# One order per engine, banks by table, own buffers, and full 128-row third chunks in a fused token, mixer and expert block

### What does this kernel compute?

```
feat = conv 2x2, stride 2, 4 channels          -> 144 tokens of 64 per image
Q, K, V = feat W + b ; h = softmax(Q K^T / 8) V Wo + bo
h = concat(h, txt)                             -> 272 tokens
x = layernorm(h)
value = x Wvp ; c = cos(base_phases), s = sin(base_phases)
pos = (cumsum(value c) c + cumsum(value s) s) / sqrt(position)
key = pi tanh(tanh(x Wk1) Wk2) ; query = pi tanh(tanh(x Wq1) Wq2)     (32 phases)
content[t] = sum over s <= t of (cos(key_s - query_t) summed over phases) (x Wvc)_s / sqrt(32 position)
gates = softmax(relu(x Wg1) Wg2) ; combined = gates0 pos + gates1 content
h = h + x + layernorm(combined; g, b) Wo + bo
z = layernorm(h) ; top-2 of 8 experts by z Wg, weights by softmax of the two
h = h + sum over experts of weight * (gelu(z W1 + b1) W2 + b2)
```

### Which lines change?

- **An order for each engine.** `PLAN` becomes five lists, one for PE, DVE, ACT, POOL and SP. The two work pieces ahead of the list become stages in it: `base` (reduction, sine and cosine of the base phases) and `taps` (the convolution of the second half).
- **Banks by table.** `BANKS` names the PSUM bank of each stage and index.
- **Own buffers.** `feat`, `qs`, `ks` (3 slots each), `y`, `cum`, `probs`, `probs_t`, `mem` and `scaled` no longer share memory; waits that kept the later user off the earlier one's buffer go, waits for ring slots come. The second layer norm's transposes count on their own semaphores (`xt2_mm`, `xt2_sb`).
- **Work moved from DVE to ACT.** k's eviction, and the second half of the softmax's transposed copy: one ACT copy of 576 columns in place of 288 on each engine.
- **Third chunk.** It now spans the last 128 keys (144 to 271), so that it overlaps the second; the mask's third block is zero for keys that the second chunk has covered. `content`, `memory` and `recall` use 128 keys in all three chunks, and DVE evicts `content` and `memory` in one instruction each, not two. The mask comes in three DMAs, not one.
- **Expert weights.** One transpose of 128x64 for a group in place of one for each window; `rows_of` is written by one DMA for each window.

```diff
+CHUNK = [(0, 0), (128, 128), (L - 128, 256)]
...
+PLAN = {
+    "pe": order("""
+qkv:0 qkv:1 scores:0 scores:1 qkv:2 qkv:3 probs_t:0 probs_t:1 scores:2 scores:3 qkv:4 mix:0 mix:1 probs_t:2
...
+            for stage, i in PLAN["sp"]:
+                if stage == "wide":
+                    n = 128 * GW[i]
+                    sp.wait_ge(S["wt_sb"], i + 1)
+                    for w in range(GW[i]):
+                        sp.dma_start(rows_of[i][:, 128 * w:128 * w + 128], wt[16 * w:16 * w + 16, i % 2, :])\
+                            .then_inc(S["rows_out"], 16)
...
+                    act.activation(ks[:, i % 3, :], ps[:, bank("qkv", i, 1), 256:256 + SI], ACT.Identity, bias=col("bk")).then_inc(S["k_sb"], 1)
...
-                    act.activation(probs_t[0:SC, i % 2, 1, :], ps[0:SC, 3 + 2 * (i % 2), 0:2 * SI], ACT.Copy)\
-                        .then_inc(S["pt_a"], 1)
+                    act.activation(probs_t[0:SC, i % 2, :, :], ps[0:SC, b0:b0 + 2, 0:2 * SI], ACT.Copy)\
+                        .then_inc(S["pt_sb"], 1)
...
-                elif stage == "probs_t":
-                    dve.wait_ge(S["pt_mm"], i + 1)
-                    dve.tensor_copy(probs_t[0:SC, i % 2, 0, :], ps[0:SC, 2 + 2 * (i % 2), 0:2 * SI])\
-                        .then_inc(S["pt_v"], 1)
...
-                    dve.tensor_tensor(blocks(vc[:, i, 0:256]), blocks(ps[:, 1, 0:256]), over(row("bvc"), 4), ALU.add)
-                    dve.tensor_tensor(blocks(vc[0:tail, i, 256:384]), blocks(ps[0:tail, 1, 256:384]),
-                                      row("bvc")[0:tail, :].unsqueeze(1).to_broadcast([tail, 2, 64]), ALU.add)\
+                    dve.tensor_tensor(blocks(vc[:, i, :]), blocks(ps[:, bank("content", i), 0:384]), over(row("bvc"), 6), ALU.add)\
                         .then_inc(S["vc_sb"], 1)
...
-                    dve.tensor_tensor(mem[:, i % 2, :, 0:full], ps[:, b0:b0 + 2, 0:full],
-                                      over(mask[:, 0:full], 2), ALU.mult)
-                    dve.tensor_tensor(mem[0:tail, i % 2, :, full:MEND], ps[0:tail, b0:b0 + 2, full:MEND],
-                                      mask[0:tail, full:MEND].unsqueeze(1).to_broadcast([tail, 2, tail]), ALU.mult)\
+                    dve.tensor_tensor(mem[:, i % 2, :, :], ps[:, b0:b0 + 2, 0:MEND], over(mask[:, :], 2), ALU.mult)\
                         .then_inc(S["mem_sb"], 1)
...
-                    for k, (m, size) in enumerate(MCH):
+                    for k, (m, q) in enumerate(CHUNK):
                         for h in range(2):
                             r = slice(64 * h, 64 * h + 64)
-                            ins = pe.matmul(ps[0:size, MEM_BANK[i] + h, MOFF[k]:MOFF[k] + L - m],
-                                            trig[r, 0, L * i + m:L * i + m + size], trig[r, 1, L * i + m:L * i + L],
+                            ins = pe.matmul(ps[:, bank("memory", i) + h, MOFF[k]:MOFF[k] + L - q],
+                                            trig[r, 0, L * i + m:L * i + m + 128], trig[r, 1, L * i + q:L * i + L],
                                             start=True, stop=True)
...
-                    for w in range(GW[i]):
-                        ins = pe.transpose(ps[0:16, 6, 128 * w:128 * w + 128], wsp[:, w, :], ident[:, :])
-                    ins.then_inc(S["wt_mm"], 1)
+                    pe.transpose(ps[0:64, bank("weights_t", i), 0:128], wsp[:, :, :].rearrange("p w k -> p (w k)"), ident[:, :])\
+                        .then_inc(S["wt_mm"], 1)
```

More of the change, by code:

```diff
@@ L93 @@
-combine:0 content:3 trig:2 memory:2 memory:3 ln2_stats:0 trig:3 ln1_stats:4 hidden:4 phase_abs:4 ln2_norm:0
-streams:4 recall:2 xn_t:3 values:4 phases:4 ln1_norm:4 phase_abs:5 bias_t:0 hidden:5 content:4 phases:5 norm_s:0
-trig:4 hidden:6 attn_out:0 ln3_stats:0 values:5 mix_gate:2 xn_t:4 content:5 phases:6 gate_z:2 hidden:7
-ln3_norm:0 streams:5 recall:3 gate_t:2 xn2_t:0 memory:4 route:0 gate_z:3 trig:5 expert:0 memory:5 gate_p:1
-route_t:0 mix_gate:3 expert:1 recall:4 phase_abs:6 phases:7 content:6 phase_abs:7 weights_t:0 values:6 streams:6
@@ L98 @@
-gate_t:3 recall:5 combine:1 ln2_stats:1 expert:2 gate_p:2 expert_out:0 expert_out:1 expert:3 ln2_norm:1
-combine:2 streams:7 values:7 content:7 expert_out:2 trig:6 norm_s:1 memory:6 attn_out:1 ln3_stats:1 gate_z:4
-trig:7 mix_gate:4 expert:4 expert_out:3 ln2_stats:2 expert:5 expert_out:4 expert:6 gate_p:3 expert_out:5
-expert_out:6 ln3_norm:1 ln2_norm:2 expert:7 memory:7 gate_t:4 xn2_t:1 recall:6 route:1 expert_out:7 norm_s:2
-route_t:1 expert:8 attn_out:2 recall:7 weights_t:1 ln3_stats:2 expert:9 ln3_norm:2 expert_out:8 gate_p:4
@@ new lines @@
+mix:6 xn_t:1 content:0 values:1 tok_out:4 tok_out:5 probs_t:7 h0_t:2 tok_out:6 hidden:1 hidden:2 mix:7 phases:1
+values:2 content:1 mix_gate:1 tok_out:7 memory:0 memory:1 recall:0 bias_t:0 h0_t:3 xn_t:2 recall:1 values:3
+combine:0 hidden:3 phases:2 content:2 hidden:4 phases:3 mix_gate:2 h0_t:4 content:3 phases:4 norm_s:0 xn_t:3
+memory:2 memory:3 attn_out:0 recall:2 hidden:5 hidden:6 recall:3 values:4 combine:1 phases:5 phases:6 xn2_t:0
+content:4 expert:0 route:0 mix_gate:3 expert:1 expert_out:0 memory:4 norm_s:1 xn_t:4 content:5 values:5
@@ L1003, in _ @@
                     pe.wait_ge(S["gelu"], 2 * i + 2)
[L1004 removed]
+                    take(bank("expert_out", i), "scaled_sb", i + 1)
                     if i == 0:
```

463 lines of the change are left out of this document (269 added, 194 removed).

### What did one profiled run look like?

One profiled execution on the slowest core, in us unless ns is written; L12 is line 12 of the kernel. 1 busy time (PEld: TensorE's weight loads), 2 busy tenths in 40 slices (PEclk: granted clock), 3 DMA queues, 4 the chain that ended last, 5 costly groups with the idle time before them and its releaser, 6 DMA issues.

```text
span 262.2 us, 4569 instructions
## 1 busy us (share of the span) xinstructions
PE 240.2 (92%) x1523; PEld 127.5 (49%) x1523; DVE 180.9 (69%) x558; ACT 155.2 (59%) x285; POOL 98.1 (37%) x87
## 2 busy tenths in 40 slices
PE   7678988889589799989999999999999999999993
PEld 5466776466345575454464433443334333434551
DVE  2798897999997998999788298955318613622223
ACT  2976775895637795376447454464654745465660
POOL 2200056336843530537813115865225232153332
PEclk9999997999959999999999999999999999999998
DMA  7740000000000000530000750014901039200502
GB/s 219 210 175 5 0 2 0 2 0 0 4 0 0 4 0 4 157 87 2 0 1 8 186 135 0 2 30 108 217 3 38 4 94 229 45 0 5 160 0 63
DMA packets 12358, 14.41 MB, mean 55 GB/s; under 512 B 6096, under 2 KB 9984, under 8 KB 12208
## 3 DMA queue, kind: packets, MB, share of 16 engines
q1 hardware_dynamic: 11760, 13.66, 20.3%
q10 hardware_dynamic: 576, 0.47, 0.7%
HBM read 12.87 MB, written 1.25 MB: 54 GB/s over the span
## 4 chain that ended last, share of the span: by engine, by line
PE 62%; DVE 24%; issue 6%; ACT 3%; POOL 2%; DMA 2%; POOLq 0%; DVEq 0%
PE ps L996 24%; PE ps L1009 22%; DVE arena L538 3%; DVE stat L557 2%; PE ps L929 2%; DVE trig L671 2%; DVE early L661 2%; DMA phase<-in_phase 2%; ACT early_p L422 2%; PE ps L963 1%; PE ps L918 1%; PE ps L955 1%; PE ps L858 1%; POOL rstd L356 1%; DVE xn L576 1%
## 5 line engine op out<-in xcount | busy, mean ns | idle before, releaser
L504 ACT ACTIVATE arena<-ps,cols 128x1024 f32<-128x1024 f32 (+2 forms) x80 | 74.6, 982 | 50.6 <-PE ps L996 30.6
L996 PE MATMUL ps<-xt,w 64*128 64x512 f32 (+2 forms) x320 | 70.0, 554 | 0.2
L386 POOL TENSOR_TENSOR acc<-acc,vs 128x512 f32<-128x512 f32 (+2 forms) x35 | 39.0, 1113 | 71.8 <-DVE vs L759 71.2
L1009 PE MATMUL ps<-arena,w 128*64 128x512 f32 (+2 forms) x320 | 65.0, 538 | 0.0
L759 DVE SCALAR_TENSOR_TENSOR vs<-ps,b_col,wide 128x512 f32<-128x512 f32 (+2 forms) x35 | 23.2, 666 | 34.6 <-PE ps L1009 33.6
L996 PEld LDWEIGHTS ps<-xt,w 64*128 64x128 f32 x320 | 27.5, 185 | 32.1 <-issue 22.9
L356 POOL TENSOR_TENSOR rstd<-vare,minus_half 128x8 f32<-128x8 f32 (+2 forms) x15 | 26.2, 1746 | 44.4 <-DVE vare L566 44.4
L1009 PEld LDWEIGHTS ps<-arena,w 128*64 128x64 f32 x320 | 20.2, 136 | 38.6 <-issue 35.2
L374 POOL TENSOR_TENSOR early<-early,turn_n 128x544 f32<-128x544 f32 x8 | 11.6, 1452 | 30.9 <-DVE early L665 30.9
L422 ACT ACTIVATE early_p<-ps,negmax 72x144 f32<-72x144 f32 x32 | 11.6, 372 | 3.6 <-DVE negmax L602 3.4
L759 DVE SCALAR_TENSOR_TENSOR acc<-ps,b_col,wide 128x512 f32<-128x512 f32 (+2 forms) x5 | 3.4, 670 | 13.7 <-DMA wide<-rows_of 10.2
(11 more groups left out here) (138 smaller groups left out, 392.9 us busy)
## 6 DMA issues: line engine op xcount, KB each, us to landing
wide<-rows_of SPq DMA_DIRECT2D x24, 256.0 KB, 5.9
wide<-rows_of SPq DMA_DIRECT2D x8, 192.0 KB, 4.4
w<-in_w SPq DMA_DIRECT2D x1, 1024.0 KB, 5.3
wide<-rows_of SPq DMA_DIRECT2D x8, 128.0 KB, 3.1
out<-res SPq DMA_DIRECT2D x6, 128.0 KB, 2.1
h0s<-in_txt SPq DMA_DIRECT2D x1, 512.0 KB, 7.2
w<-in_w SPq DMA_DIRECT2D x1, 512.0 KB, 6.1
arena<-in_x_a SPq DMA_DIRECT2D x1, 288.0 KB, 4.4
```

Source lines behind the costliest of these rows:

```text
L386: pool.tensor_tensor(acc[:, g % 2, 0:128 * GW[g]], acc[:, g % 2, 0:128 * GW[g]], scaled[:, i % 2, 0:128 * GW[g]], ALU.add).then_inc(S["acc ...
L504: act.activation(hidden_e[:, k % 4, 0:2 * n].rearrange("p (h t) -> p h t", h=2), ps[:, 2 * j:2 * j + 2, 0:n], ACT.Gelu, bias=col("b1", 2 * ...
L996: ins = pe.matmul(ps[:, 2 * j + h, 0:n], w1[r, c:c + 128], xt[r, GC[g]:GC[g] + n], start=True, stop=True)
L1009: ins = pe.matmul(ps[64 * h:64 * h + 64, OUT_BANK[i % 2], 0:n], w2[:, 2 * (i % E) + j, :], hidden_e[:, (2 * i + j) % 4, n * h:n * h + n], ...
```

### How fast was the old version?

| | us |
|---|---|
| runs, median (lowest to highest) | 265.88 (263.69 to 266.16) |
| profiled execution, its own time | 263.95 |
| span of its trace, first to last instruction | 262.2 |
| PE busy | 240.2 |
| DVE busy | 180.9 |
| ACT busy | 155.2 |
| POOL busy | 98.1 |

### Faster or slower?

Change in run time: -2.6%.

The changed kernel took 257.55 us (median of four runs, 256.52 to 264.03) against 264.78 for the kernel before, timed beside it; the ratio is 0.974, 95% interval 0.967 to 0.980. It is faster, by 2.6%. Ratios here, and in all that follows, leave out executions of either kernel that lie more than 1.5% above its fastest; medians take in all of them. A later repeat gave 0.978 (0.972 to 0.983).

The account below looks back on a forecast made before the run. DVE was taken to set the pace before the first expert, PE after it: 87.2 + 161.5 = 248.7, 8.0 us earlier, so 263.95 - 8.0 = 256.0 us. Adjusted to the runs' median: 257.0, range 251.5 to 264.

Parts of the forecast that it names:

- The likeliest case: Whole kernel: earlier first expert and less PE work left give 256.0 us, own range 252.5 to 260; chance 0.56.
- Term 1: Ahead of the first expert: DVE has less to do, so `expert:0` begins at 87.2 instead of 94.53, 7.3 us earlier.
- given back: Rival, ahead of the first expert: DVE's waits grow by 5 us, `expert:0` at about 92, time near 261; chance 0.16.
- Term 2: From first expert to PE's last transposes: 161.5 us instead of 162.15, from moved stages, `weights_t`, fewer shape changes and waits.
- What was costed at nothing: Extra mask DMAs, own buffers, ring-slot waits, and eight table loads from `expert:0` to `expert:10`, 10 us on ACT: no cost.
- The weights come late: Rival, expert groups: small weight DMAs delay DVE's scaling and PE; 272 us at 4 us late in four groups; chance 0.08.
- It does not do what it says: Rival: DVE's chain only changes places, `expert:0` no earlier, fewer shape changes pay for moved work: 262 to 265; chance 0.07.

Follow-up runs that it names:

- the run with one list: Changed kernel with one list for all engines, the order and banks of before, other edits kept: 266.3 us; rerun with `base` at its old place, 264.48 us.
- the alternating run: Changed kernel with `expert` and `expert_out` alternating in PE's list from `expert_out:9` to `expert:29`, not in twos and threes: 265.31 us, ratio 1.003 to the kernel before.

### Why was the prediction right, point by point?

**The forecast** was 257.0 us, 256.0 for a run like the profiled one, and 256.52 came. The median of the runs was 257.55. The likeliest case was the one that happened: the time fell because the first expert came earlier. The path to it was only in part the one that the prediction gives.

**Term 1** said 85.2 for the last layer norm's multiplication and 87.2 for `expert:0`; 83.93 and 85.69 came. The sizes held: the longer `content` and `memory` save 0.27 us a pair (0.26 taken). The reasoning has a hole, though. The 3.56 and 2.85 us of copy and k's eviction were subtracted as if DVE's work ahead of the first expert were one dense queue. It is not: in the softmax stretch DVE idles, and the run with one list shows that the same relief alone gives nothing. What the relief opened was filled by the work that the new orders moved forward. The clock was missing as well: the earlier trace rows showed 0.95 and 0.92, and the prediction passed over it. The same code with the clock at 0.85 and 0.91 in those stretches has its first expert at 92.42, which is the number I had written beside "given back", for another reason. Set against the kernel before at a like clock, the first expert is some 5 us earlier, not 7.3: that the profiled execution came out close to 87.2 owes something to luck, a clock of 1.00 that made up for a smaller gain.

**Term 2** said 161.5 us from the first expert to the last transposes; 163.74 came, and the two parts were off in opposite directions. PE's idle time was put at 4.5, most of it ahead of group 1's experts, and is 2.6 by the window, with 1.1 ahead of those. The saving by shapes was put at 5.6 and is about 3. The price of one change was right (0.17 in the alternating run); the count of 35 was not what decides. In groups 1 to 3 the experts in twos save 1.8 us, start to start (46.32 to 44.50), while the `expert_out`s, which already stood in eight pairs there, save nothing. The third chunk saves 1.5. In group 4 (256 columns), where PE's weight loads wait for gelus, twos lose 0.5. And the second expert ran at the low clock (0.50 from 89.6 us): 13.58 us for group 0's experts, 12.40 in the run with idle matmuls, where the clock stood at 1.00.

**What was costed at nothing** shows no price of note. No wait in the changed kernel's profile leads to the mask's DMAs. The table loads, 15 in all, took 1.283 us each and stood beside PE's work, but for two waits of PE for gelus behind the first expert, 0.41 and 0.65 us; the run with 18 more confirms a load's price as its own duration. The Trainium skill ("ScalarE: Activation LUTs", What ACT_TABLE_LOAD costs) gives about 2.66 us for each switch; by that price an estimate of the 18 loads is 47.9 us of ACT's time (18 x 2.66). The windows show 24.9, sines included, and the activation follows a load within 0.02 us: the rest of the page's price does not show here. `base` in the stream was costed at 3.4 us with its wait, against 0.9 saved at the start; put back, it made no difference that could be measured.

**The rivals.** "The weights come late" did not happen: no wait of PE in the changed kernel leads back to the spreading DMA. It was near, as said: with one bank chosen otherwise PE waits 4.85 us in one group. "It does not do what it says" is what the edits without the orders do.

### What carries over to other kernels?

Relief for an engine counts only in the stretch where that engine sets the pace; elsewhere it becomes idle time until the order brings work forward, so price an edit and the order that uses it together, and by stretch. A table of PSUM banks belongs to one order: move a stage and look first at who last read its bank. Read the clock column of each stretch before and after, and take more than one profile of the same code before a difference of 2% is put down to it.
